# A graph network's end stage: where a batch's square roots and coefficient columns stand in the order of work

## The chip, the cores and the metric

The kernel runs on one core of a Trainium2 chip. Time is the device time of one execution in microseconds (us); three runs of the kernel before gave a median of 3684.73 us. The engines are named as in the profile: PE is TensorE, DVE is VectorE, ACT is ScalarE, POOL is GpSimd, SP is SyncE (here it only issues DMAs).

## The reference, cut to what matters

Two graph layers over 6250 nodes with 256 features and 106250 edges, each followed by a residual add and a layer norm. The change touches only what follows the last segment sum of the second layer:

```
def _layernorm(x, axis=-1, eps=1e-05):
    m = jnp.mean(x, axis=axis, keepdims=True)
    v = jnp.var(x, axis=axis, keepdims=True)
    return (x - m) / jnp.sqrt(v + eps)

h_agg = jax.ops.segment_sum(m, dst, num_segments=num_nodes)
h_out = clifford_linear(h_hc + h_agg, upd_w, upd_b)
...
x = _layernorm(x + _L1_gnn_ref(...), axis=-1)
```

## The kernel before, in words

The nodes stand in 49 blocks of 128 rows (one row to a partition, 256 features in the free dimension). Three long stages over the edges (sorting and gathering, the first layer's sums, the second layer's sums) take the first 3572 us or so; the change does not touch them. After the last edge group the **end stage** begins. It works block by block, and the 49 blocks make 7 batches of 7 (BN = 7, BATCHES = 7, numbered from 0), because the mean and the variance of a batch's seven blocks are handled together.

For one block b of batch g (j is its place in the batch, 0 to 6) the work goes over three engines:

- ACT stages the block's edge sums (L920), two blocks ahead of use, into one of two buffers.
- PE transposes them in two 128x128 pieces (L1791) into a single PSUM bank. It does this one block ahead: `turn(b + 1)` stands before the products of block b.
- ACT copies the transposed block out (L924). PE may neither multiply block b nor transpose block b + 1 before that copy.
- PE multiplies by the folded weights (L1803, four matmul records to a block) into the PSUM bank j of seven.
- DVE adds the bias part (L1448) and then the residual (L1451), which gives y1. Three buffers hold y1 for three batches.

After the seventh block of a batch, DVE takes the statistics: seven L1301, seven L1306, then L1309 adds epsilon and signals `eps1_added`. ACT makes the square roots (L928, function `root`), which wait for `eps1_added`. DVE then makes the reciprocals (L1463) and the shift column (L1465, function `coefficients1`), which signals `coef_ready`. With these ACT normalises each block (L936, function `normalise1`); for batch g - 2 that is woven into batch g, one block after each copied block. After a batch's seventh normalised block SP stores it (L508).

The order on each engine is written out by hand, without a planner; waits are on semaphores only. Two places matter here:

- On ACT, `root(g - 1)` stands after the seventh block of batch g (L952 and L953 in the listing), and the last normalising of batch 5 is a run of seven L936 after the loop, with the root of batch 6 behind it.
- On DVE, `coefficients1(g - 1)` stands behind the whole of `residual1(g)`, so behind batch g's statistics. And the first L936 of batch g on ACT waits for the coefficients of batch g - 2, made behind the statistics of batch g - 1.

The last batch is normalised by DVE itself: reciprocal (L1478), a wait until batch 4's store has landed (`out_stored[0]`), seven L1482, and SP's two last stores (L515 and L516).

Of the kernel before, what the change touches and what calls it, by code (L numbers as in the profile page):

```python
# [5 lines left out]
ALU = mybir.AluOpType  # L6
# [18 lines left out]
def build_gnn(nc, x, src, dst, edge_type, edge_weight, rel, msg_w, msg_b, upd_w, upd_b, gate_w, gate_b, out):  # L25
# [36 lines left out]
    SRC_FIRST = MASKS  # L62
    CHECK_AT = 36
    EPS = 1e-5
    B4 = 4
    CB = C // B4
    BN = max(d for d in range(1, 2 * UNROLL) if NB % d == 0)
    BATCHES = NB // BN
# [13 lines left out]
    with ExitStack() as ctx:  # L82
        def sb(name, shape, dt):
            return ctx.enter_context(nc.sbuf_tensor(name, shape, dt))

        def sem(name):
            return ctx.enter_context(nc.semaphore(name))
# [145 lines left out]
        mean_var = [sb(f"mean_var{q}", [P, 2 * BN], F32) for q in range(2)]  # L233
        under_root = [sb(f"under_root{q}", [P, 2 * BN], F32) for q in range(2)]
        roots = [sb(f"roots{q}", [P, 2 * BN], F32) for q in range(2)]
        rroots = [sb(f"rroots{q}", [P, 2 * BN], F32) for q in range(2)]
        shift = [sb(f"shift{q}", [P, BN], F32) for q in range(2)]
# [131 lines left out]
        coef_ready = sem("coef_ready")  # L369
# [31 lines left out]
        std_ready = sem("std_ready")  # L401
        rstd_ready = sem("rstd_ready")
# [10 lines left out]
        def columns(engine, table, first, n, most):  # L413

            _, values = nc.values_load_multi_w_load_instructions(  # L415
                table[0:1, ds(first, n)], engines=(engine,), min_val=0, max_val=most,
                skip_runtime_bounds_check_because="the tables hold only what most allows")
            return values
# [104 lines left out]
        def _(pool):  # L523
# [27 lines left out]
            for k in range(RK):  # L551
                pool.tensor_tensor(rel_out[0:RT, k * W1:k * W1 + C].rearrange("p (b c) -> p b c", b=B4),
                                   rel_sb[0:RT, k * C:(k + 1) * C].rearrange("p (b c) -> p b c", b=B4),
                                   gate_wb[0:RT, :].rearrange("p (c b) -> p b c", b=B4), ALU.mult).then_inc(gate_terms, 1)

# [74 lines left out]
        def _(act):  # L630
# [77 lines left out]
            def keep_forward(k, m, peel=False):  # L708
                g, q = k * DEEP + m, m % 2
                if peel:  # L710
                    stores = None if m < 2 else m // 2
                else:
                    stores = k * (DEEP // 2) + m // 2
                keep_early_rows(row_bank_forward, kept_forward, g, q, g + 1, stores, 0, IN_FORWARD[q])
# [56 lines left out]
            keep_forward(ROUNDS - 1, DEEP - 1)  # L771
            act.wait_ge(weights_in, 16 * (2 * B4 * B4 + 2))
            for m in range(2):
                for o, c in ((0, 3), (1, 2), (2, 3)):
                    p0, c0 = (o % 2) * CB, (2 * m + o // 2) * C + c * CB
                    act.mul(w_nat[p0:p0 + CB, c0:c0 + CB], w_nat[p0:p0 + CB, c0:c0 + CB], -1.0).then_inc(negated, 1)
            act.copy(upd_bias[:, :].rearrange("p (c b) -> p b c", b=B4),
                     bias_raw[:, :].rearrange("p (b c) -> p b c", b=B4)).then_inc(upd_bias_ready, 1)
# [139 lines left out]
            def stage(b):  # L918

                act.copy(staged[b % 2], acc1[:, b * W1:b * W1 + C]).then_inc(staged_ready, 1)  # L920

            def copy_turned(b):
                act.wait_ge(turned_done, b + 1)
                act.copy(turned[b % 2], turned_bank[:, 0:C]).then_inc(turned_copied, 1)  # L924

            def root(g):
                act.wait_ge(eps1_added, g + 1)
                act.activation(roots[g % 2][:, 0:BN], under_root[g % 2][:, 0:BN], ACT.Sqrt).then_inc(std_ready, 1)  # L928

            def normalise1(g, j):  # L930
                q = g % 2
                if j == 0:
                    act.wait_ge(coef_ready, BATCHES + g + 1)
                    if g >= 2:
                        act.wait_ge(out_stored[q], g // 2 * 16)
                y = act.activation(y_out[q][:, j * C:(j + 1) * C], y1[g % 3][:, j * C:(j + 1) * C], ACT.Identity,  # L936
                                   scale=rroots[q][:, j:j + 1], bias=shift[q][:, j:j + 1])
                if j == BN - 1:
                    y.then_inc(out_built, 1)
# [4 lines left out]
            for g in range(BATCHES):  # L944
                for j in range(BN):
                    b = g * BN + j
                    copy_turned(b)
                    if b + 2 < NB:
                        stage(b + 2)
                    if g >= 2:  # L950
                        normalise1(g - 2, j)
                if g:  # L952
                    root(g - 1)  # L953
            for j in range(BN):
                normalise1(BATCHES - 2, j)
            root(BATCHES - 1)
# [3 lines left out]
        def _(dve):  # L960
# [37 lines left out]
            for b in range(NB):  # L998
# [11 lines left out]
                if b == CHECK_AT + 2:  # L1010
# [14 lines left out]
                                          op0=ALU.mult, op1=ALU.add))  # L1025
# [4 lines left out]
                                          op0=ALU.mult, op1=ALU.add))  # L1030
            link(dve.tensor_tensor(starts[0:NBX, 6:7], starts[0:NBX, 5:6], starts[0:NBX, 1:2], ALU.add))
            link(dve.tensor_scalar(below_next, iota_t[0:NBX, :], starts[0:NBX, 6:7], None, ALU.is_lt))
            for k in range(3):
                link(dve.tensor_copy(start_bf[0:NBX, k:k + 1], starts[0:NBX, 0:1]))
                if k < 2:
                    link(dve.tensor_tensor(starts[0:NBX, 0:1], starts[0:NBX, 0:1], start_bf[0:NBX, k:k + 1], ALU.subtract))
            dve.scalar_tensor_tensor(out=in_block, in0=iota_t[0:NBX, :], scalar=starts[0:NBX, 5:6], in1=below_next,
                                     op0=ALU.is_ge, op1=ALU.mult).then_inc(table_sel, 1)
# [5 lines left out]
            for k in range(2):  # L1044
                sl = slice(k * TH, (k + 1) * TH)
                link(dve.scalar_tensor_tensor(out=off_f[:, sl], in0=iota_t[0:1, sl], scalar=float(P),
                                              in1=bank[5 + 2 * k][0:1, 0:TH], op0=ALU.mult, op1=ALU.add))
# [5 lines left out]
            with dve.If(unsorted > 0):  # L1053
# [10 lines left out]
                with dve.Fori(0, NB) as b:  # L1064
# [4 lines left out]
                                             op0=ALU.is_lt, op1=ALU.mult).then_inc(counted, 1)  # L1069
# [225 lines left out]
            def pairs_of(ap, k):  # L1295

                return ap.rearrange("p (j two) -> p j two", two=2)[:, :, k]

            def mean_and_var(y, q, n, under, stats_sem, var_sem, eps_sem):
                for j in range(BN):  # L1300
                    bn = dve.bn_stats(stats[:, 6 * j:6 * j + 6], y[:, j * C:(j + 1) * C])  # L1301
                bn.then_inc(stats_sem, 1)
                dve.wait_ge(stats_sem, n)
                dve.sem_inc(wait_holder, 1)
                for j in range(BN):
                    bn = dve.bn_aggr(mean_var[q][:, 2 * j:2 * j + 2], stats[:, 6 * j:6 * j + 6])  # L1306
                bn.then_inc(var_sem, 1)
                dve.wait_ge(var_sem, n)
                dve.tensor_scalar(under, pairs_of(mean_var[q], 1), EPS, None, ALU.add).then_inc(eps_sem, 1)  # L1309

# [127 lines left out]
            edges1(PAIRS - 1, last=True)  # L1438


            def residual1(g):
                if g >= 3:
                    dve.wait_ge(out_built, g - 2)
                for j in range(BN):
                    b = g * BN + j
                    p = b % 2
                    dve.wait_ge(linear_done, b + 1)
                    dve.scalar_tensor_tensor(out=agg_part[p], in0=msg_bias[:, :], scalar=acc1[:, b * W1 + C:b * W1 + C + 1],  # L1448
                                             in1=linear_bank[j][:, 0:C], op0=ALU.mult, op1=ALU.add).then_inc(agg_ready, 1)
                    dve.wait_ge(agg_ready, b + (BN + 1))  # L1450
                    y = dve.scalar_tensor_tensor(out=y1[g % 3][:, j * C:(j + 1) * C], in0=agg_part[p],  # L1451
                                                 scalar=dst_scale[:, b:b + 1], in1=nodes[:, b * C:(b + 1) * C],
                                                 op0=ALU.mult, op1=ALU.add)
                y.then_inc(y1_ready, 1)
                dve.wait_ge(y1_ready, g + 1)
                if g >= 2:
                    dve.wait_ge(out_built, g - 1)
                mean_and_var(y1[g % 3], g % 2, g + 1, under_root[g % 2][:, 0:BN], stats1_ready, var1_ready, eps1_added)

            def coefficients1(g):  # L1460
                q = g % 2
                dve.wait_ge(std_ready, g + 1)
                dve.reciprocal(rroots[q][:, 0:BN], roots[q][:, 0:BN]).then_inc(rstd_ready, 1)  # L1463
                dve.wait_ge(rstd_ready, g + 1)
                dve.scalar_tensor_tensor(out=shift[q][:, :], in0=pairs_of(mean_var[q], 0), scalar=-1.0,  # L1465
                                         in1=rroots[q][:, 0:BN], op0=ALU.mult, op1=ALU.mult).then_inc(coef_ready, 1)

            dve.wait_ge(rel_rows_ready, PAIRS * sum(BY_PE))
            dve.wait_ge(dst_scale_ready, 2)
            dve.wait_ge(nodes_ready, NB)  # L1470
            dve.sem_inc(agg_ready, BN)
            residual1(0)
            for g in range(1, BATCHES):
                residual1(g)
                coefficients1(g - 1)
            last, q = BATCHES - 1, (BATCHES - 1) % 2
            dve.wait_ge(std_ready, BATCHES)
            dve.reciprocal(rroots[q][:, 0:BN], roots[q][:, 0:BN]).then_inc(rstd_ready, 1)  # L1478
# [352 lines left out]
```

## Time and profile before

| | us |
|---|---|
| median of three runs (3683.57 to 3687.77) | 3684.73 |
| the profiled execution | 3683.32 |
| its span in the profile | 3681.5 |
| end stage, from the last edge group to the end of the span | about 110 |
| one batch of seven blocks, batches 2 to 6 | 13.4 to 15.2 |

Of the whole span PE is busy for 3010.4 us, DVE for 2636.5 and POOL for 2580.5, but these are averages over stages with different limits; for this change only the last 110 us count. In a timeline row the first number is the start, the second the busy time, and what stands in brackets is the idle time ahead and what ended it. A row with "x7" merges seven operations. Operations of one engine may overlap by about 0.1 us, since the next is issued before the last has drained, so the pace is read from one start to the next. PEclk is the granted clock as a share of the full 2.4 GHz.

### The profile page before, as it was taken

What the parts mean: (1) busy time and instruction counts of PE and PEld (TensorE: products, weight loads), DVE (VectorE), ACT (ScalarE), POOL (GpSimd) and SP (SyncE); (2) the same over time, 40 slices, a digit from 0 to 9 for tenths busy, and PEclk for the clock granted to TensorE, in tenths of its full rate; (3) what the DMA queues carried; (4) which work ended last, traced back from release to release, by engine and by line L of the source; (5) the groups of instructions that cost most, each with busy time, mean ns of one, the idle gap of its engine ahead of it and who ended that gap; (6) DMA issues with size and microseconds to landing.
All of it is one profiled execution on the core that took longest, in us unless ns stands there. A gap on an engine that the chain in (4) does not pass through costs nothing. (4 is left out here: it accounts for less than half of the span.)

```text
span 3681.5 us, 98704 instructions
## 1 busy us (share of the span) xinstructions
PE 3010.4 (82%) x23260; PEld 2486.5 (68%) x23261; DVE 2636.5 (72%) x9263; ACT 1485.0 (40%) x5473; POOL 2580.5 (70%) x2666
## 2 busy tenths in 40 slices
PE   7999999999999678788887887468888877777775
PEld 5988888888888566666666666346666655555554
DVE  7666666666665566667676666878888878778776
ACT  3655665665556444444444444621111111111114
POOL 2777777777777777777777777257777777777750
PEclk9999999999999999999999999789999999999998
DMA  5333333333322444444444444355656656556542
GB/s 143 109 104 104 105 106 105 106 106 105 105 103 98 130 142 143 142 141 143 142 142 143 142 143 142 109 158 173 180 172 181 176 174 181 172 175 183 173 134 70
DMA packets 375749, 506.45 MB, mean 138 GB/s; under 512 B 186608, under 2 KB 234296, under 8 KB 375596
## 3 DMA queue, kind: packets, MB, share of 16 engines
q0 software_dynamic: 98736, 234.36, 22.9%
q1 hardware_dynamic: 207465, 178.27, 16.5%
q10 hardware_dynamic: 69520, 93.50, 7.2%
q8 instruction: 10, 0.16, 0.0%
q14 instruction: 18, 0.15, 0.0%
HBM read 345.52 MB, written 160.33 MB: 137 GB/s over the span
## 5 line engine op out<-in xcount | busy, mean ns | idle before, releaser
L624 POOL DMA_INDIRECT ring<-scaled_nodes,gather_idx x880 | 860.0, 977 | 371.4 <-issue 284.6
L590 POOL DMA_INDIRECT rows_by_source<-ring,scatter_idx x880 | 867.2, 985 | 296.3 <-issue 219.3
L1584 PE MATMUL bank<-rel_parts,acc 125*128 125x258 bf16 x7920 | 961.9, 274 | 103.5 <-DVE acc L1154 103.5
L605 POOL DMA_INDIRECT ring<-in_x_dram,gather_idx x880 | 840.5, 955 | 285.6 <-issue 285.6
L1584 PEld LDWEIGHTS bank<-rel_parts,acc 125*128 125x128 bf16 x7920 | 756.5, 98 | 249.8 <-DVE acc L1154 144.9
L1759 PE MATMUL bank<-product,onehot_w 128*128 128x257 f32 x1760 | 499.7, 406 | 181.8 <-DVE product L1388 177.4
L1759 PEld LDWEIGHTS bank<-product,onehot_w 128*128 128x128 f32 x1760 | 290.8, 193 | 298.1 <-issue 199.0
L885 ACT CAST gather_idx<-records 128x4 int32 (+1 forms) x220 | 43.3, 197 | 970.7 <-DMA ring<-scaled_nodes,gather_idx 970.7
L1238 DVE TENSOR_TENSOR acc<-acc,bank 128x129 f32 x880 | 255.0, 290 | 246.2 <-PE bank L1647 159.1
L1726 PE MATMUL bank<-rel_parts,ring 125*128 125x257 bf16 x2640 | 376.7, 278 | 54.8 <-DVE ring L1376 54.7
L1402 DVE TENSOR_TENSOR acc<-acc,bank 128x257 f32 x880 | 368.1, 418 | 70.6 <-PE bank L1759 13.3
L1154 DVE TENSOR_SCALAR acc<-types_early,iota_type 125x256 bf16<-125x256 bf16 (+1 forms) x1760 | 363.9, 285 | 10.6 <-ACT types_early L694 7.7
L797 ACT ACTIVATE ring<-ring,weight 128x128 f32<-128x128 f32 x880 | 281.4, 390 | 215.0 <-DMA ring<-in_x_dram,gather_idx 196.9
L702 ACT COPY product<-bank 128x258 f32<-128x258 f32 x660 | 225.4, 376 | 323.8 <-PE bank L1584 316.5
L1726 PEld LDWEIGHTS bank<-rel_parts,ring 125*128 125x128 bf16 x2640 | 244.5, 99 | 156.3 <-DVE ring L1376 95.1
L1388 DVE TENSOR_TENSOR product<-ring 128x257 f32<-128x257 f32 x660 | 243.2, 424 | 140.9 <-DMA ring<-scaled_nodes,gather_idx 135.0
L1573 PE MATMUL bank<-ident,type_col 128*128 128x128 f32 x1320 | 250.9, 299 | 107.5 <-issue 55.8
L1656 PE MATMUL bank<-ring,product 128*128 128x129 f32 x2200 | 282.9, 275 | 0.0
L727 ACT ACTIVATE ring<-bank,weight 128x128 f32<-128x128 f32 x880 | 251.7, 369 | 75.0 <-PE bank L1593 43.7
L1573 PEld LDWEIGHTS bank<-ident,type_col 128*128 128x128 f32 x1320 | 181.7, 190 | 146.1 <-issue 78.8
L1647 PE MATMUL bank<-ring,onehot_w 128*128 128x129 f32 x1760 | 245.8, 282 | 26.7 <-ACT ring L797 23.9
L1656 PEld LDWEIGHTS bank<-ring,product 128*128 128x128 f32 x2200 | 264.1, 192 | 0.0
(220 smaller groups left out, 4208.0 us busy)
## 6 DMA issues: line engine op xcount, KB each, us to landing
ring<-early_relation_rows SPq DMA_DIRECT2D x220, 387.0 KB
ring<-rows_by_source SPq DMA_DIRECT2D x220, 325.0 KB
early_relation_rows<-product ACTq DMA_DIRECT2D x220, 258.0 KB
early_relation_rows<-product ACTq DMA_DIRECT2D x220, 129.0 KB
records<-edge_records SPq DMA_DIRECT2D x880, 2.0 KB
rows_by_source<-ring,scatter_idx POOLq DMA_INDIRECT x880
ring<-in_x_dram,gather_idx POOLq DMA_INDIRECT x880
ring<-scaled_nodes,gather_idx POOLq DMA_INDIRECT x880
```

Of the source, the lines that this page charges most:

```text
L590: pool.indirect_dma_start(row_dram, bass.IndirectOffsetOnAxis(ap=scatter_idx[m][:, s:s + 1], axis=0), out_rows[m][:, s * W0:(s + 1) * W0], ...
L605: pool.indirect_dma_start(xg[q][:, s * H:(s + 1) * H], None, x_halves, bass.IndirectOffsetOnAxis(ap=gather_idx[q][:, s:s + 1], axis=0)).th ...
L624: pool.indirect_dma_start(hg[q][:, s * W1:(s + 1) * W1], None, h_dram, bass.IndirectOffsetOnAxis(ap=gather_idx[q][:, s:s + 1], axis=0)).th ...
L797: scaled = act.mul(xs[q][:, s * W0:s * W0 + H], xg[q][:, s * H:(s + 1) * H], weight[q][:, s:s + 1])
L1154: eq = dve.tensor_scalar(early_onehot[q][:, k * num * P:(k + 1) * num * P], types_early[0:RT, 0:num * P], iota_type[0:RT, k:k + 1], None, ...
L1238: dve.tensor_tensor(here, here, sum_bank[q][s], ALU.add).then_inc(acc0_added, 1)
L1402: dve.tensor_tensor(here, here, bank[s % SUM_BANKS][:, 0:C + 1], ALU.add).then_inc(acc1_added, 1)
L1573: mm = pe.matmul(spread[:, t * P:(t + 1) * P], type_col[q][:, t:t + 1].broadcast_to([P, P]), ident[:, :], start=True, stop=True)
L1584: mm = pe.matmul(banks[t][:, 0:W1], early_onehot[q][:, c0:c0 + P], rel_part[part][:, k * W1:(k + 1) * W1], start=(part == 0 and k == 0), s ...
L1656: mm = pe.matmul(run_bank[q], run_onehot[q][:, j * P:(j + 1) * P], run_rows[q][:, j * W0:j * W0 + H + 1], start=(j == 0), stop=(j == RUN - 1))
L1726: mm = pe.matmul(row_bank[q][t][:, 0:C + 1], type_onehot[q][:, c0:c0 + P], rel_part[part][:, k * W1:k * W1 + C + 1], start=(part == 0 and ...
L1759: pe.matmul(bank[s % SUM_BANKS][:, 0:C + 1], onehot_w[q][:, s * P:(s + 1) * P], product[q][:, s * W1:s * W1 + C + 1], start=True, stop=Tru ...
```

## The change

On ACT, `root(g - 1)` moves from behind the seventh block of batch g to behind the third (j = 2). On DVE, `coefficients1(g - 1)` moves from behind batch g's statistics to behind the fifth block (j = 4). No operation is added or removed; the waits of the moved operations move with them.

```diff
--- before.py
+++ after.py
@@ -62,6 +62,7 @@
     SRC_FIRST = MASKS
     CHECK_AT = 36
     EPS = 1e-5
+    ROOT_AT, COEFFICIENTS_AT = 2, 4
     B4 = 4
     CB = C // B4
     BN = max(d for d in range(1, 2 * UNROLL) if NB % d == 0)
@@ -949,8 +950,8 @@
                         stage(b + 2)
                     if g >= 2:
                         normalise1(g - 2, j)
-                if g:
-                    root(g - 1)
+                    if g and j == ROOT_AT:
+                        root(g - 1)
             for j in range(BN):
                 normalise1(BATCHES - 2, j)
             root(BATCHES - 1)
@@ -1438,6 +1439,14 @@
             edges1(PAIRS - 1, last=True)
 
 
+            def coefficients1(g):
+                q = g % 2
+                dve.wait_ge(std_ready, g + 1)
+                dve.reciprocal(rroots[q][:, 0:BN], roots[q][:, 0:BN]).then_inc(rstd_ready, 1)
+                dve.wait_ge(rstd_ready, g + 1)
+                dve.scalar_tensor_tensor(out=shift[q][:, :], in0=pairs_of(mean_var[q], 0), scalar=-1.0,
+                                         in1=rroots[q][:, 0:BN], op0=ALU.mult, op1=ALU.mult).then_inc(coef_ready, 1)
+
             def residual1(g):
                 if g >= 3:
                     dve.wait_ge(out_built, g - 2)
@@ -1451,28 +1460,20 @@
                     y = dve.scalar_tensor_tensor(out=y1[g % 3][:, j * C:(j + 1) * C], in0=agg_part[p],
                                                  scalar=dst_scale[:, b:b + 1], in1=nodes[:, b * C:(b + 1) * C],
                                                  op0=ALU.mult, op1=ALU.add)
+                    if g and j == COEFFICIENTS_AT:
+                        coefficients1(g - 1)
                 y.then_inc(y1_ready, 1)
                 dve.wait_ge(y1_ready, g + 1)
                 if g >= 2:
                     dve.wait_ge(out_built, g - 1)
                 mean_and_var(y1[g % 3], g % 2, g + 1, under_root[g % 2][:, 0:BN], stats1_ready, var1_ready, eps1_added)
 
-            def coefficients1(g):
-                q = g % 2
-                dve.wait_ge(std_ready, g + 1)
-                dve.reciprocal(rroots[q][:, 0:BN], roots[q][:, 0:BN]).then_inc(rstd_ready, 1)
-                dve.wait_ge(rstd_ready, g + 1)
-                dve.scalar_tensor_tensor(out=shift[q][:, :], in0=pairs_of(mean_var[q], 0), scalar=-1.0,
-                                         in1=rroots[q][:, 0:BN], op0=ALU.mult, op1=ALU.mult).then_inc(coef_ready, 1)
-
             dve.wait_ge(rel_rows_ready, PAIRS * sum(BY_PE))
             dve.wait_ge(dst_scale_ready, 2)
             dve.wait_ge(nodes_ready, NB)
             dve.sem_inc(agg_ready, BN)
-            residual1(0)
-            for g in range(1, BATCHES):
+            for g in range(BATCHES):
                 residual1(g)
-                coefficients1(g - 1)
             last, q = BATCHES - 1, (BATCHES - 1) % 2
             dve.wait_ge(std_ready, BATCHES)
             dve.reciprocal(rroots[q][:, 0:BN], roots[q][:, 0:BN]).then_inc(rstd_ready, 1)
```

## Rows read from the trace of the kernel before

**Rows 1.** The page of the kernel before: its first line.

```profile
span 3681.5 us, 98704 instructions
```

**Rows 2.** Busy time by stretch, end stage; each stretch begins with a batch's first VectorE operation.

```profile
core 0: us, PE busy (x) PEld busy (x) DVE busy (x) ACT busy (x) POOL busy (x), PEclk, DMA share, GB/s
3587.36:3597.40 10.04, 4.37 (x25) 3.45 (x23) 9.54 (x33) 2.14 (x7) 0.00 (x0) 0.83 0.00 0
3597.40:3612.60 15.20, 10.55 (x42) 8.42 (x42) 10.07 (x32) 8.11 (x22) 0.00 (x0) 0.78 0.18 61
...
3626.69:3640.80 14.11, 9.46 (x42) 7.58 (x42) 10.10 (x33) 7.91 (x22) 0.00 (x0) 0.88 0.20 67
...
3654.79:3668.22 13.43, 7.88 (x34) 6.42 (x34) 9.80 (x31) 6.94 (x18) 0.00 (x0) 0.87 0.20 69
```

**Rows 3.** Waits from 3572 us to the end: total us, times, longest us.

```profile
ACT acc L936 <- DVE shift L1465: 31.7, 6, 7.0
...
DVE rroots L1478 <- ACT roots L928: 3.7, 1, 3.7
```

**Rows 4.** Timeline of VectorE in batch 1: start us, us, engine, line, operation.

```profile
3587.36 0.47 DVE L1448 SCALAR_TENSOR_TENSOR product<-msg_bias,acc,bank 128x256 f32<-128x256 f32 x1
...
3593.86 2.38 DVE L1301 BATCH_NORM_STATS2 stats<-ring 128x6 f32<-128x256 f32 x7
...
3597.01 0.17 DVE L1309 TENSOR_SCALAR under_root<-mean_var 128x7 f32<-128x7 f32 x1
3597.09 0.19 DVE L1463 RECIPROCAL rroots<-roots 128x7 f32<-128x7 f32 x1
...
3597.40 0.47 DVE L1448 SCALAR_TENSOR_TENSOR product<-msg_bias,acc,bank 128x256 f32<-128x256 f32 x1
```

**Rows 5.** Timeline of ScalarE, end of batch 3 and head of batch 4.

```profile
3621.24 0.20 ACT L928 ACTIVATE roots<-under_root 128x7 f32<-128x7 f32 x1
...
3626.80 0.60 ACT L936 ACTIVATE acc<-acc,shift,rroots 128x256 f32<-128x256 f32 x1 [4.80 <-DVE shift L1465]
```

**Rows 6.** Timeline of TensorE, heads of batches 2 and 4: the transposes, a pair to a block.

```profile
3600.67 0.64 PE L1791 MATMUL bank<-ident,product 128*128 128x128 f32 x2
...
3602.81 0.63 PE L1791 MATMUL bank<-ident,product 128*128 128x128 f32 x2
...
3627.80 0.41 PE L1791 MATMUL bank<-ident,product 128*128 128x128 f32 x2 [4.64 <-ACT onehot_w L924]
...
3629.72 0.63 PE L1791 MATMUL bank<-ident,product 128*128 128x128 f32 x2
...
3631.68 0.38 PE L1791 MATMUL bank<-ident,product 128*128 128x128 f32 x2
...
3632.76 0.38 PE L1791 MATMUL bank<-ident,product 128*128 128x128 f32 x2
```

**Rows 7.** Timeline of TensorE in the edge loop: work after idle gaps of about 2 us.

```profile
2569.01 1.20 PE L1759 MATMUL bank<-product,onehot_w 128*128 128x257 f32 x4 [2.38 <-DVE product L1388]
...
2863.44 2.06 PE L1759 MATMUL bank<-product,onehot_w 128*128 128x257 f32 x4 [2.54 <-DVE product L1388]
...
3461.86 1.13 PE L1759 MATMUL bank<-product,onehot_w 128*128 128x257 f32 x4 [1.90 <-DVE product L1388]
```

**Rows 8.** Timeline of all engines, the tail after the last batch's statistics.

```profile
3668.05 0.17 DVE L1309 TENSOR_SCALAR under_root<-mean_var 128x7 f32<-128x7 f32 x1
...
3668.56 3.55 ACT L936 ACTIVATE acc<-acc,shift,rroots 128x256 f32<-128x256 f32 x7 [5.50 <-DVE shift L1465]
...
3672.24 0.20 DVE L1478 RECIPROCAL rroots<-roots 128x7 f32<-128x7 f32 x1 [3.71 <-ACT roots L928]
3672.47 2.35 DVE L1482 TENSOR_SCALAR acc<-ring,mean_var,rroots 128x256 f32<-128x256 f32 x7
3674.85 0.32 SPq L515 DMA_DIRECT2D out_dram<-acc  x1
```

**Rows 9.** DMA issues: KB each, median us from issue to landing.

```profile
out_dram<-acc SPq DMA_DIRECT2D x6, 896.0 KB, 4.1
```

## The prediction

> **What bounds the kernel now.** I read the profile from the end backwards: first the busy time by stretch, one stretch to a batch, then the waits of the last 110 us, then the timelines of the engines around one batch. The span is 3681.5 us [rows 1], the same execution took 3683.32 us, and the three runs have their median at 3684.73, so 1.4 us above the profiled one. Everything before 3572 us is untouched by the change, instruction for instruction.
>
> In the end stage a batch takes 15.20 us, then three times about 14.1, and 13.43 at last [rows 2]. Batch 1 took only 10.04. In batch 1 DVE was busy 9.54 of 10.04 us, in the others about 10.1 of 14.1; PE about 9.5 and ACT 7.9. So no engine is full: they wait for each other in turn. The waits say where: ACT's first normalising of a batch (L936) waited for the shift column six times, 31.7 us in total [rows 3]. While ACT stands there, it copies no transposed block, so PE is idle too (4.64 us at the head of batch 4 [rows 6]); when PE comes back, its clock falls to half. So the loop is: DVE finishes statistics of batch g - 1, makes the columns of g - 2, ACT moves, PE moves, and DVE has only one block in store and waits for PE. It runs at DVE's statistics plus PE's seven blocks, one after the other.
>
> **The change part by part.**
>
> *1. The columns leave the batch head.* What is normalised in batch g then needs columns that DVE made in the middle of batch g - 1. ACT no longer stops at the head of a batch. It stops at the moved root instead, behind the third block: root(g - 1) needs the statistics of g - 1. When it stands there, PE has three blocks of batch g ready, and DVE goes from its statistics straight into these. Is that store enough? Let R be the end of L1309, that is, the release of the root. DVE starts its first block at R - 0.1 (3597.01 + 0.17 against the operation that follows 0.08 after it starts [rows 4]). Its pace without waits is (3593.86 - 3587.36)/7 = 0.93 us a block, so it wants the fourth block at R + 2.7. On the other side, at the head of batch 4 PE started 1.00 us after ACT's L936 [rows 5, 6], of which L936 itself held ACT for some 0.5; with the root (0.20 us [rows 5]) in its place PE starts at about R + 0.65. A block takes PE 1.08 us at full clock (3631.68 to 3632.76 [rows 6]), and its result is ready about 0.2 after the next transposes begin: the fourth block at R + 1.9, the fifth at R + 3.0, the sixth at R + 4.1. All are ahead of DVE. So **DVE becomes the bound**.
>
> *2. The price of the columns at the new place.* L1463 starts at 3597.09 and the next block at 3597.40: 0.31 us [rows 4]. They are moved, not added. DVE's cycle of a batch is then what batch 1 showed with the columns in it: 3597.40 - 3587.36 = 10.04 us, with no wait for PE. The bounds: 0.1 less if a pipe gap closes, 0.15 more if the reciprocal has to drain behind L1451. The root is far ahead (at R + 0.2, while DVE asks at R + 4.5), so this wait costs nothing; were it late, all of the batch's last two blocks and its statistics would be queued behind it.
>
> *3. Sum of the stage at full clock.* Batch 1 starts at 3587.36 as now, since the three blocks it has in store are made before ACT stops. Five batches later batch 6 starts at 3587.36 + 5 x 10.04 = 3637.6. Its blocks, columns and statistics take 6.50 + 0.31 + (3597.01 - 3593.86 = 3.15) + 0.17 = 10.1, so R of batch 6 is 3647.7. Before it was 3668.05 + 0.17 = 3668.2 [rows 8]. That is **20.5 us** off.
>
> *4. ACT and the columns, the other way round.* ACT wants the first column of batch g - 2 one block after its copy of batch g's first block. Counted from R of the batch before, it copies the fifth block at about R + 1.2 and goes on at PE's 1.08: the next batch's first at R + 4.5, and wants the columns at R + 5.0. DVE has them at R - 0.1 + 5 x 0.93 + 0.3 = R + 4.9. That is close, but ACT has slack: seven blocks take PE 7.6 us of a 10.04 us cycle. Cost nothing; without that cover it would be a few tenths a batch.
>
> *5. PE's clock.* At 10.04 us a cycle and 7.8 us from PE's first transposes to its last product, PE is idle for about 2.3 us a batch, at the root. What the trace shows of such gaps: after 1.90 us the products ran at full clock (four in 1.13 us); after 2.38 the first ran at full clock (1.20) and the clock fell during the next; after 2.54 four took 2.06 us, half clock (1.2 GHz) [rows 7]. There are six gaps of 1.8 to 1.92 with no drop, and three of 2.38 to 2.54, all with one. 2.3 us is nearest to the latter, so I take a drop. It lasts about two blocks: 1.92 us and 1.96 us instead of 1.08 after the resume at 3627.80 [rows 6]. Then the fifth block is ready at R + 0.65 + 1.92 + 1.96 + 0.2 = R + 4.7, and DVE wants it at R + 3.6: **1.2 us** a drop (other resumes here give 0.9 to 2.3). But a drop heals itself: PE is then busy for 9.4 us of a cycle of 11.2, the gap is 1.8 us, and at 1.8 to 1.9 the clock stayed. So every second batch, 3 of the 6 gaps: 3.6 us back. The bounds are none (0) and all six (7.2).
>
> [...]
>
> *6. The tail.* Now, after the last statistics, ACT normalises batch 5 (seven L936, from 3668.56 for 3.55 us), then makes the last root, and DVE's L1482 start at 3672.47, 4.25 us after R [rows 8]. After the change the columns of batch 5 are ready at the fifth block of batch 6 (R of batch 5 + 4.9), ACT has finished the seven by about + 8.5, and the last R comes at + 10.1. The root follows at once: 0.03 + 0.20 + 0.23 = 0.5 us from R to L1482. That is **3.8 us** off. What is late next would be the store of batch 4, which L1482 waits for: it is issued when ACT has done batch 6's seventh block, at about + 4.3, and lands 4.1 us later [rows 9], at + 8.4, ahead of + 10.6. On SP the two stores stay in order. The last two stores and the wait for them stay as they are, 6.7 us from 3674.85 to the end of the span; they no longer run right behind batch 5's store, which may give some tenths that I leave out.
>
> *The sum:* 20.5 - 3.6 + 3.8 = **20.7 us** off. Against its own execution that gives 3683.3 - 20.7 = 3662.6, against the median 3684.7 - 20.7 = **3664.0**, which I predict.
>
> **The rivals.**
>
> *A. The clock holds through all gaps* (at most one drop). For it: the gap is 0.1 us shorter than the shortest that fell, and the work around it is denser than in the edge loop. Against it: three of three there. 20.5 + 3.8 = 24.3 off: 3660.4.
>
> *B. Every resume is slow.* For it: before the change every batch from 2 on starts so. Against it: those gaps were 4.64 us and more. 20.5 - 7.2 + 3.8 = 17.1 off: 3667.6.
>
> *C. PE becomes the bound at half clock throughout, and the kernel is slower than before.* The place: with no long run of full work, the clock might never come back between the roots. At half clock a block takes 2.14 us (3600.67 to 3602.81 [rows 6]). The 39 blocks from the eleventh on, from 3588.1, end at 3671.6; add about 1.1 for DVE's last block and 3.3 for the statistics: R at 3676.0, 7.8 later than now, less the 3.8 of the tail: 4.0 us slower, 3688.7. It decides once the mean block takes over 14.1/7 = 2.0 us. Against it: after each resume in this trace the clock was back within about three blocks, and PE has more work per us after the change, not less.
>
> *D. The change does only half of what it says:* ACT misses the columns at each head (point 4 is 0.1 us close) and stands there again, with DVE short of blocks behind it. For it: the small margin. Against it: the 2.3 us of slack behind ACT. With half the stage's gain and the tail: 10.3 + 3.8 = 14.1 off: 3670.6.
>
> **How the numbers follow.** Drops in every second gap or so, as in the sum, 0.45; A 0.27; B 0.18; C 0.03; D 0.07. The range leaves out C and most of D: its lower end is A less 0.15 x 6 for a pipe gap and about 1 us for the scatter of the median: 3658.5; its upper end is B plus 6 x 0.15 and up to 2 us of scatter (the runs before reach from 3683.57 to 3687.77): 3670.5. A measurement of this kernel can tell about 0.2%, 7.4 us, from no change. The sum, A, B and D lie beyond it (14 us and more); C lies within it, at + 0.1%. So faster 0.96, same 0.03, slower 0.01.
>
> **What would show it.** Right: first L1448 of a batch to the next in 10.0 to 11.3 us, alternating; DVE busy over 90% from 3587 us on; ACT's longest wait at L928 for L1309, not at L936; PE's gaps near 2.3 and 1.8 us with PEclk falling after the longer ones; the seven L936 of batch 5 ended before the last L1309; 0.5 us from there to L1482. Wrong: waits of DVE's L1448 for L1803 in every batch with a pace of 2.1 us on PE (C), ACT waiting at L936 for the shift column (D), a wait of L1482 for a store (point 6).

## The result, and the profile after

The changed kernel took 3658.99 us in the median (four runs, 3655.74 to 3660.17) against 3684.7 before: a ratio of 0.9928, 95% interval 0.991 to 0.9945. That is 25.7 us off where 20.7 were forecast (3664.0, range 3658.5 to 3670.5). The median lies just inside the range's lower end; the ratio times the median before gives 3658.2, just outside it. The direction was right, the size too small. The profiled execution took 3659.01 us, 24.3 less than the one of before, and 24.3 is what rival A said (the clock holds through all gaps).

First the page's first line, then busy time by stretch, from each batch's first VectorE operation to the next one's (the last stretch ends with the release of the last root); columns as in [rows 2]. Lines have moved: L1448 is now L1457, L1451 L1460, L1309 L1310, L928 L929, L936 L937, L1791 L1792, L1803 L1804; the moved reciprocal and shift are L1445 and L1447, the tail's L1478 and L1482 are L1479 and L1483.

```profile
span 3657.2 us, 98704 instructions
```

```profile
3587.37:3597.41 10.04, 7.78 (x42) 6.44 (x42) 9.54 (x33) 6.15 (x18) 0.00 (x0) 1.00 0.01 2
...
3607.44:3617.63 10.19, 7.78 (x42) 6.30 (x42) 9.66 (x32) 7.67 (x22) 0.00 (x0) 1.00 0.27 90
...
3637.72:3647.85 10.13, 4.31 (x22) 3.37 (x22) 9.64 (x32) 7.51 (x18) 0.00 (x0) 1.00 0.32 108
```

A cycle of about 14.1 us has become one of 10.04, with DVE busy for 9.5 of it. The granted clock is 1.00 in each stretch, against 0.78 to 0.88 in [rows 2].

The waits from 3568 us on (total us, times, longest us) show that ACT's wait has moved from the normalising of [rows 3] to the root, and that it is shorter in sum (16.0 us for 31.7); DVE's one wait for the products, 2.9 us, is the very first block:

```profile
ACT roots L929 <- DVE under_root L1310: 16.0, 7, 2.5
...
PE bank L1792 <- ACT onehot_w L925: 13.7, 7, 2.4
...
DVE product L1457 <- PE bank L1804: 2.9, 1, 2.9
...
ACT acc L937 <- DVE shift L1447: 0.8, 1, 0.8
```

DVE's timeline in batch 1, the counterpart of [rows 4], with the moved pair between the fifth and the sixth block, and DVE's tail, the counterpart of [rows 8]:

```profile
3587.37 0.47 DVE L1457 SCALAR_TENSOR_TENSOR product<-msg_bias,acc,bank 128x256 f32<-128x256 f32 x1
...
3591.93 0.19 DVE L1445 RECIPROCAL rroots<-roots 128x7 f32<-128x7 f32 x1
3592.16 0.17 DVE L1447 SCALAR_TENSOR_TENSOR shift<-mean_var,rroots 128x7 f32<-128x7 f32 x1
3592.24 0.47 DVE L1457 SCALAR_TENSOR_TENSOR product<-msg_bias,acc,bank 128x256 f32<-128x256 f32 x1
...
3597.33 0.17 DVE L1310 TENSOR_SCALAR under_root<-mean_var 128x7 f32<-128x7 f32 x1
...
3647.68 0.17 DVE L1310 TENSOR_SCALAR under_root<-mean_var 128x7 f32<-128x7 f32 x1
3648.12 0.20 DVE L1479 RECIPROCAL rroots<-roots 128x7 f32<-128x7 f32 x1 [0.27 <-ACT roots L929]
3648.36 2.35 DVE L1483 TENSOR_SCALAR acc<-ring,mean_var,rroots 128x256 f32<-128x256 f32 x7
```

The pair costs 3592.24 - 3591.93 = 0.31 us. From the last L1310 to L1483 it is 0.68 us, before it was 4.42 [rows 8].

PE's timeline, transposes only: the gap at the root, and the pace behind it.

```profile
3598.14 0.41 PE L1792 MATMUL bank<-ident,product 128*128 128x128 f32 x2 [2.26 <-ACT onehot_w L925]
...
3599.25 0.38 PE L1792 MATMUL bank<-ident,product 128*128 128x128 f32 x2
...
3618.37 0.41 PE L1792 MATMUL bank<-ident,product 128*128 128x128 f32 x2 [2.41 <-ACT onehot_w L925]
...
3619.48 0.38 PE L1792 MATMUL bank<-ident,product 128*128 128x128 f32 x2
```

Gaps of 2.26 and 2.41 us, and a block in 1.11 us behind both: full clock. None of the six fell.

**Where the 24.3 us went.** The last add of the edge loop started at 3573.32 instead of 3571.53 (1.8 later), but batch 0's statistics end at the same time, since PE's clock was full at the head of batch 0 this time (1.8 back). From the first L1310 to the last it is 3647.68 - 3587.29 = 60.4 us, before 3668.05 - 3587.28 = 80.8: 20.4 off. The tail up to the last normalising: 3.7. From there to the end of the span 8.8 us instead of 9.0: 0.2. That the total meets rival A's 24.3 so exactly is in part luck: it needs the two 1.8 to cancel, and neither was in the sum.

The edge loop's last add wanders between executions of kernels that don't differ there: it starts anywhere from 3567.3 to 3577.1 in the traces of this study. So below I judge by the time from the first to the last L1310, the operation that releases a batch's root. It is called **the stage**, and it holds six cycles.

### The profile page after: what moved, and what is told of

It reads as the page before. It is cut to its first block, busy times and chain, and to the rows that moved or that the text cites. A ratio compares the mean times of both kernels' runs of the same rounds, so it can differ in the third digit from the quotient of the medians.

```text
span 3657.2 us, 98704 instructions
## 1 busy us (share of the span) xinstructions
PE 2995.6 (82%) x23260; PEld 2475.8 (68%) x23261; DVE 2640.3 (72%) x9263; ACT 1481.8 (41%) x5473; POOL 2581.1 (71%) x2666
## 4 chain that ended last, share of the span: by engine, by line
issue 23%; DMA 23%; POOL 19%; SPq 17%; DVE 13%; PE 2%; DVEq 2%; ACT 1%; POOLq 0%; ACTq 0%
POOL ring L606 16%; DMA ring<-scaled_nodes,gather_idx 16%; SPq L465 9%; SPq L416 6%; DMA records<-edge_records 6%; DVE product L1389 4%; POOL rows_by_source L591 2%; DVE acc L1403 1%; DVE product L1394 1%; SPq L452 1%; DVE ring L1377 1%; DMA rows_by_source<-ring,scatter_idx 1%; DVE stats L1302 1%; PE bank L1585 1%; POOL ring L625 1%
## 5 line engine op out<-in xcount | busy, mean ns | idle before, releaser
L728 ACT ACTIVATE ring<-bank,weight 128x128 f32<-128x128 f32 x880 | 251.0, 368 | 73.5 <-PE bank L1594 50.2
```

## The experiments

**1. The root alone, and the columns alone.**

```
e1: in residual1, without "if g and j == COEFFICIENTS_AT: coefficients1(g - 1)";
    coefficients1(g - 1) again behind residual1(g)
e2: -                    if g and j == ROOT_AT:
    -                        root(g - 1)
    +                if g:
    +                    root(g - 1)
```

> Root at the third block, columns back behind the batch's statistics. Theory M (the columns' place alone carries the gain of the stage; the root only has to be made before DVE asks): ACT waits at L936's counterpart for the shift column at each batch head as before, cycles of about 14.1 us, last seven normalisings again behind the last statistics: 3683 to 3686, no change from before. Rival N (each of the two moves brings a part): 3665 to 3678.

Measured: 3682.42, ratio 0.9998 (0.9988 to 1.0007). The stage took 80.8 us, as before to 0.1 us. The waits from 3570 us on:

```profile
ACT acc L937 <- DVE shift L1447: 30.2, 6, 5.6
...
ACT roots L929 <- DVE under_root L1310: 2.4, 1, 2.4
```

The root moved, and its only effect is that ACT's first wait is split in two.

> Columns at the fifth block, root back behind the seventh. Theory M: once ACT is not stopped at the batch head by late columns, it reaches the root of batch g - 1 at about 3.3 us after that batch's L1309, and DVE asks for it 4.5 us after; so DVE never waits, cycles stay at 10.0 us and the time is that of the changed kernel, 3657 to 3661, with ACT's and PE's idle time moved to the batch head. Rival N: DVE stands at the fifth block until ACT has done the seventh, with two blocks and the statistics queued behind it; cycles of 12 us and more, 3670 to 3680.

Measured: 3656.32, ratio 0.9927 (0.9911 to 0.9944), the stage 60.4 us, like the changed kernel. The waits from 3570 us on hold no wait of DVE for a root but the last:

```profile
ACT acc L937 <- DVE shift L1447: 11.6, 6, 3.3
...
DVE rroots L1479 <- ACT roots L929: 0.3, 1, 0.3
```

So theory M holds: **the columns' place carries the whole gain; the root's move brings nothing that can be measured.** The late root is still made before DVE asks for it. There is one more thing in this trace: PE's clock fell behind two of its gaps, and the cycles stayed at 10.04 us all the same. The gap now stands at the batch head, when PE's work is further ahead of DVE, so the half-clock blocks are hidden (DVE asks for the block begun at 3617.82 only after its L1310 at 3621.79):

```profile
3617.82 0.41 PE L1792 MATMUL bank<-ident,product 128*128 128x128 f32 x2 [2.41 <-ACT onehot_w L925]
```

(the next pairs of transposes follow after 1.50 and 2.13 us; DVE's L1310 comes 10.05 us after the one before). So the root's place does matter for one thing: in this trace two drops cost nothing, while in e9 below, with the root at the third block, two drops cost 2.3 us. One trace of each is all there is on that.

**2. The tail.**

```
e3: -                    if g and j == COEFFICIENTS_AT:
    +                    if 0 < g < BATCHES - 1 and j == COEFFICIENTS_AT:
    ...
    +            coefficients1(BATCHES - 2)      (behind the loop over residual1)
```

> As the changed kernel, but the columns of batch 5 alone are made behind the statistics of batch 6. Both theories: the seven normalisings of batch 5 fall back between the last statistics and the last root, and cost 3.8 us: 3.8 above the changed kernel (3662.8), stage cycles unchanged. If the tail was hidden anyway (by the store of batch 4, for instance): under 1 us above it.

Measured: 3662.71, ratio 0.9945 (0.9927 to 0.9963). From the last L1310 to the last normalising it is 3651.97 - 3647.55 = 4.42 us, to the hundredth what it was before the change, so the tail is worth 3.74. The expectation of unchanged cycles failed in two of six: they took 11.24 and 10.97 us. Each stands behind a gap after which PE went at half clock, though the gaps (2.27 and 2.25 us) are as long as those of the changed kernel. The first of them and the gap behind it (the transposes' line has moved to L1793):

```profile
3595.87 0.41 PE L1793 MATMUL bank<-ident,product 128*128 128x128 f32 x2 [2.27 <-ACT onehot_w L925]
...
3607.12 0.41 PE L1793 MATMUL bank<-ident,product 128*128 128x128 f32 x2 [1.78 <-ACT onehot_w L925]
```

Behind 3595.87 the next two pairs follow after 1.82 and 2.06 us, not 1.11 and 1.09; the cycle is 1.20 us longer, and the next gap has shrunk to 1.78 and holds. That is what point 5 of the prediction describes, one drop and its healing. The second drop, in the last batch, cost 0.93.

**3. How much slack ACT has.**

```
e4: -    ROOT_AT, COEFFICIENTS_AT = 2, 4
    +    ROOT_AT, COEFFICIENTS_AT = 2, 6
```

> Columns behind the seventh block, ahead of the statistics. They are then made about 1.6 us after ACT wants them at the batch head. Theory of slack (point 4 of the prediction): ACT stands there 1.6 us and that much less at the root; DVE has its blocks in store, cycles 10.0 us, time equal to the changed kernel within 1 us (3658 to 3660). Rival D (no slack: a late column costs in full): 6 x 1.6 = 10 us more, 3669.

Measured: 3656.66, ratio 0.993 (0.9911 to 0.9948). The stage took 59.8 us, 0.1 us a cycle less than the changed kernel, though ACT waited for the columns six times:

```profile
ACT acc L937 <- DVE shift L1447: 11.0, 6, 2.6
```

A late column costs nothing up to here, and rival D is out: the close margin of point 4 did not matter.

**4. How many blocks the root leaves in store, and what the clock adds.**

```
e5:  -    ROOT_AT, COEFFICIENTS_AT = 2, 4
     +    ROOT_AT, COEFFICIENTS_AT = 0, 4
e12: e5, and on PE ahead of turn(b + 1):
     +                if b % BN == 1 and b // BN >= 1:
     +                    pe.wait_ge(agg_ready, b + 1)
     +                    for _ in range(7):
     +                        pe.matmul(linear_bank[b % BN][:, C:2 * C], ident[:, :], both_t[:, 0:C], start=True, stop=True)
```

> Root behind the first block, columns at the fifth. Only one block is in store when the statistics end. By the prediction's reckoning DVE wants the second block at R + 0.8 and has it at R + 1.9, then goes at PE's pace: cycle 10.0 + 1.6 = 11.6 us and PE's gap 3.8 us. Clock theory K1 (a gap well beyond 3 us drops the clock): 1.7 to 2 us more in each, 3676 to 3681 in all. K2 (clock holds through such gaps when the work around is dense): 3668 to 3670.

Measured: 3677.96, ratio 0.999 (0.998 to 1.0): nearly all of the gain is gone. DVE's cycles are 14.34, 13.51, 13.55, 14.11, 13.40 and 13.37 us. PE stood still for 3.94 to 4.09 us each time, and each time its clock fell (transposes, one batch):

```profile
3587.53 0.66 PE L1792 MATMUL bank<-ident,product 128*128 128x128 f32 x2 [3.96 <-ACT onehot_w L925]
3589.69 0.64 PE L1792 MATMUL bank<-ident,product 128*128 128x128 f32 x2
3591.82 0.63 PE L1792 MATMUL bank<-ident,product 128*128 128x128 f32 x2
3593.41 0.38 PE L1792 MATMUL bank<-ident,product 128*128 128x128 f32 x2
```

> Root behind the first block, as in the earlier run, with seven idle products (3.0 us) in PE's gap of 3.9 us. Theory: the price of that place is 1.6 us a batch in store and the rest clock; with the clock held the cycle is 11.6 us instead of 13.4 to 14.3, and six of them bring the time to 3668 to 3670. Rival (the wait's place alone costs it): cycles stay above 13 us.

Measured: 3672.37, ratio 0.9971 (0.9962 to 0.998). With the gap filled, the clock held behind all six, and the cycles are 11.7 us but for one of 11.9; 11.6 was worked out. Two of them, DVE's timeline:

```profile
3581.37 0.17 DVE L1310 TENSOR_SCALAR under_root<-mean_var 128x7 f32<-128x7 f32 x1
3593.11 0.17 DVE L1310 TENSOR_SCALAR under_root<-mean_var 128x7 f32<-128x7 f32 x1
3604.85 0.17 DVE L1310 TENSOR_SCALAR under_root<-mean_var 128x7 f32<-128x7 f32 x1
```

So of what a root behind the first block costs (82.3 - 60.4 = 21.9 us of stage), 10.1 is the missing store (70.5 - 60.4) and 11.8 the clock (82.3 - 70.5). The clocked time shows only part of it: it scattered from 3661.5 to 3677.8, more than any other run here, and its median stands above the 3668 to 3670 expected; only the cycles of the one profiled execution are settled.

**5. Stall and clock in the kernel before.**

```
e11: the kernel before, and on PE ahead of turn(b + 1):
     +                if b % BN == 1 and b // BN >= 2:
     +                    pe.wait_ge(agg_ready, b + 1)
     +                    for _ in range(9):
     +                        pe.matmul(linear_bank[b % BN][:, C:2 * C], ident[:, :], both_t[:, 0:C], start=True, stop=True)
```

> The kernel before with nine idle products (3.9 us, results unused, into the unused half of a PSUM bank) in PE's gap of 4.64 us at the head of batches 2 to 6, so that the clock holds. It splits the stage's 20.4 us into stall and clock. Theory: after a held gap the last L1448 comes 6.7 us after PE's first transposes instead of 8.3 to 9.5, so 1.6 to 2.8 us a batch, 8 to 9 us in all: 12 us of the gain is then the stall alone. Rival (the clock cost nothing, since DVE's statistics hide it): under 2 us.

Measured: 3675.16, ratio 0.9973 (0.9964 to 0.9983), the stage 73.5 us instead of 80.8: 7.2 off, where 8 to 9 were expected; the rival's "under 2" is out. Behind a filled gap (the 18 records are the idle products) the clock holds:

```profile
3607.18 4.05 PE L1801 MATMUL bank<-both_t,ident 128*128 128x256 f32 x18
3611.98 0.41 PE L1791 MATMUL bank<-ident,product 128*128 128x128 f32 x2 [0.76 <-ACT onehot_w L924]
...
3613.10 0.38 PE L1791 MATMUL bank<-ident,product 128*128 128x128 f32 x2
```

The cycles are 12.4 to 12.5 us in batches 3 to 5, where they were 14.0 to 14.1. In batch 2 the gap had been 6.79 us, longer than the fill; 2.9 us were left, the clock fell, and it took 14.10 (15.19 before). So the 20.4 us of the stage split into at least 7.2 of clock and at most 13.2 of stall.

**6. When does the clock fall?**

```
e6, e7: ahead of mean_and_var, with counts (0, 1, 2, 3, 4, 6, 0) and (6, 4, 3, 2, 1, 0, 0):
    +                for j in range((0, 1, 2, 3, 4, 6, 0)[g]):      (e7: its own counts)
    +                    dve.bn_stats(spare[:, 6 * j:6 * j + 6], y1[g % 3][:, j * C:(j + 1) * C])
```

> The changed kernel with 0, 1, 2, 3, 4, 6 and 0 more statistics operations (0.34 us each, results unused) ahead of the statistics of batches 0 to 6: PE's gaps become about 1.8, 2.6, 3.0, 3.3, 3.6 and 4.3 us amid dense work. K1: a gap counts with the sparse work around it (the edge loop's 2.38 us gaps had another 0.32 us idle and 0.41 us of work ahead, some 3.1 us), so here drops begin at 3.0 us or a little more: none at 1.8 and 2.6, one each at 3.3, 3.6, 4.3; 5.5 us of added work plus 3 to 4 times 1.2: 3668 to 3670. Rival K3 (a matter of chance at any gap over 2 us): a drop at 2.6 too, or none at some longer one.

> The same with 6, 4, 3, 2, 1, 0, 0 operations: gaps of about 3.8, 3.6, 3.3, 3.0, 2.6 and 2.3 us. It tells length from place in the stage. K1: drops at the first three, none at 2.6 and 2.3, time as in the run with rising gaps. K3: drops where the length does not explain them.

Measured, one execution each: 3662.61 and 3661.99 us. Both are lower than expected, since fewer drops came than expected and both edge loops ended early (3569.2 and 3567.3). With rising length, two gaps out of e6:

```profile
3605.03 0.41 PE L1795 MATMUL bank<-ident,product 128*128 128x128 f32 x2 [2.91 <-ACT onehot_w L926]
3606.14 0.38 PE L1795 MATMUL bank<-ident,product 128*128 128x128 f32 x2
...
3616.43 0.41 PE L1795 MATMUL bank<-ident,product 128*128 128x128 f32 x2 [3.62 <-ACT onehot_w L926]
3618.16 0.63 PE L1795 MATMUL bank<-ident,product 128*128 128x128 f32 x2
```

and two out of e7:

```profile
3598.09 0.41 PE L1795 MATMUL bank<-ident,product 128*128 128x128 f32 x2 [3.10 <-ACT onehot_w L926]
3599.20 0.38 PE L1795 MATMUL bank<-ident,product 128*128 128x128 f32 x2
...
3609.10 0.41 PE L1795 MATMUL bank<-ident,product 128*128 128x128 f32 x2 [3.24 <-ACT onehot_w L926]
3610.54 0.64 PE L1795 MATMUL bank<-ident,product 128*128 128x128 f32 x2
```

Theory K1 wanted a drop from about 3.0 us on. There is one behind 3.24, 3.62, 3.74 and 4.22 us, none behind 3.09 and 3.10. Below 3 us no gap of these two runs fell (2.91, 2.60, 2.59, 2.43, 2.26), but in e3 one of 2.27 and one of 2.25 did. So length alone does not decide between 2.2 and 3.2 us. To see whether the kernel's order of work does, the changed kernel ran again, unchanged:

> The changed kernel once more, for its scatter and for a second look at the clock. Theory K3 as it now stands (after gaps of 2.2 to 2.6 us the clock falls in some cases and holds in others of the same length, 4 of 15 so far): none to three of the five gaps of 2.2 to 2.4 us followed by a pace of 2.1 us, each such cycle 11.2 us instead of 10.04. If the drops seen so far hung on the other kernels' order of work: none. Time 3656 to 3661.

Measured: 3659.58, ratio 0.9936 (0.9923 to 0.9948). Its profiled execution was the slowest of its five, 3666.78. In it the same gaps, in the same kernel, fell twice:

```profile
3603.62 0.41 PE L1792 MATMUL bank<-ident,product 128*128 128x128 f32 x2 [2.26 <-ACT onehot_w L925]
...
3605.48 0.64 PE L1792 MATMUL bank<-ident,product 128*128 128x128 f32 x2
...
3614.87 0.41 PE L1792 MATMUL bank<-ident,product 128*128 128x128 f32 x2 [1.78 <-ACT onehot_w L925]
```

The cycles with a drop took 11.24 and 11.09 us, the others 10.05 (10.19 once), and the gap after the first drop was 1.78 and held. Counted over all traces of this stage: gaps of 2.2 to 2.6 us amid dense work, 6 drops in 19; 2.9 to 3.24 us, 2 in 5 (3.24, and the 2.9 left in e11); 3.6 us and more, every one. So within this range neither the length nor the kernel's order of work decides alone, which is what K3 said; from 3.6 us on the clock always fell, which is against K3's "any gap". The two drops also account for this execution: 7.8 us above the first one, of which 3.7 is a later end of the edge loop (3577.07), 1.7 batch 0, with about two blocks at half clock, and 2.3 the two drops.

The edge loops of the fourteen traces hold many more gaps, and there the clock falls more readily. After a gap of 2.38 to 2.67 us it was below full within 3.5 us of the resume in 37 of 42 cases; in the end stage it was 1 of 7 at that length. After a gap of 1.7 to 1.95 us it was 21 of 100 there, and none of eight (1.78 and 1.79 us) in the end stage. So where the gap stands counts as well as how long it is. A short burst just ahead (0.41 us of work behind another idle 0.32) is not what makes the edge loop different: with it 32 of 36 fell, without it 5 of 6. What does is not shown.

**7. A version that beats both kernels.**

```
e8:                    dve.scalar_tensor_tensor(out=agg_part[p], ...).then_inc(agg_ready, 1)
    +                    if j:
    +                        dve.wait_ge(y1_ready, b)
    +                        dve.bn_stats(stats[:, 6 * (j - 1):6 * j], y1[g % 3][:, (j - 1) * C:j * C])
                         dve.wait_ge(agg_ready, b + (BN + 1))
                         ...
    (y1_ready is counted by block, the seventh bn_stats stands behind the loop)
e10: e8, last batch: DVE builds blocks 0 to 3 (tensor_scalar), ACT blocks 6, 5, 4 (activation with shift),
     SP stores block 6's rows when ACT has built them, the rest when all are built
```

> The changed kernel with the statistics of block j - 1 (L1302) issued between the bias and the residual of block j, so that they fill the 0.11 us that the residual waits behind its own bias operation, and DVE's idle time in batch 0, where PE sets the pace of 1.08 us. If DVE's chain bounds the stage as found: 0.7 us less in each batch from 1 on and about 1.5 in batch 0, some 5 to 6 us below the changed kernel: 3653 to 3654. If the gap between the two operations is not a wait that other work can fill: no less than 3658.

Measured: **3649.26** (five runs, 3648.11 to 3650.86), ratio 0.991 (0.9896 to 0.9924). The cycle is 9.28 us instead of 10.04. DVE's timeline, two blocks: each operation starts 0.33 to 0.39 after the one before.

```profile
3593.57 0.48 DVE L1457 SCALAR_TENSOR_TENSOR product<-msg_bias,acc,bank 128x256 f32<-128x256 f32 x1
3593.96 0.42 DVE L1461 BATCH_NORM_STATS2 stats<-acc 128x6 f32<-128x256 f32 x1
3594.30 0.47 DVE L1463 SCALAR_TENSOR_TENSOR acc<-product,dst_scale,nodes 128x256 f32<-128x256 f32 x1
3594.68 0.48 DVE L1457 SCALAR_TENSOR_TENSOR product<-msg_bias,acc,bank 128x256 f32<-128x256 f32 x1
```

In the changed kernel the residual starts 0.51 us behind its own bias operation, and a block takes 0.91; with the statistics operation between them a block takes 1.11. So a statistics operation costs 0.20 us there instead of about 0.33 behind the loop, 0.13 less: the 0.11 of waiting that it fills, and a little more. Six of the seven are moved between (a batch's first block has none), and six times 0.13 is the 0.76 of a cycle. Batch 0, from the last add of the edge loop to its L1310, takes 12.4 us instead of 14.0. Six cycles and batch 0 together: 6.3 us, against 5 to 6 expected. The rest of the 9.7 us between the two medians lies in the edge loop, whose last add came 3.5 us earlier in this trace. The weaving also takes the clock out of play: PE waits 0.9 us at most, and the granted clock was 1.00 from 3574 to 3636 us.

> The woven kernel, with the last batch's normalising shared: four blocks on DVE, three on ACT (which needs the shift column first, 0.25 us), and the last block's rows stored as soon as ACT has built them. DVE's seven L1483 take 2.35 us; the longer of the two shares should end after 1.9 us: 0.5 us below the woven kernel in the trace, from the last L1310's counterpart to the end of the span; too little for the clocked time to tell. If the end hangs on the store's landing alone: no change.

Measured: 3650.58, ratio 0.9912 (0.9899 to 0.9925), no gain; 0.5 us were expected in the trace. The last values are built earlier, ACT's last at 3647.21 + 1.58 = 3648.8, 2.3 us after the last L1310's counterpart ends, against 2.9 in e8; but the stores took longer to land, and from the last L1310's counterpart to the end of the span it is 9.9 us, against 9.5 in e8. DMA over the last stretch (last column GB/s):

```profile
3650.00:3651.00 1.00, 0.00 (x0) 0.00 (x0) 0.00 (x0) 0.00 (x0) 0.00 (x0) 0.50 0.93 180
3651.00:3652.00 1.00, 0.00 (x0) 0.00 (x0) 0.00 (x0) 0.00 (x0) 0.00 (x0) 0.50 0.86 158
```

With a DMA share (the column before it) of 0.9 these 2 us move half of what e8's last store moved at a share of 1.0 (345 and 353 GB/s). Batch 5's store is now closer to the last one; whether it is the cause was not tried.

## Why the prediction was right, and where it was wrong

- *What bounds the stage (opening, point 1):* right. The loop was DVE's columns, ACT, PE, DVE; e1 keeps it and keeps the time, e2 breaks it and has the gain. That three blocks in store are enough and one is not, is shown by e5 and e12 (11.7 us against 11.6 worked out).
- *Point 2, price of the columns:* right, 0.31 us; cycle 10.04 as read from batch 1 of the kernel before.
- *Point 3, the stage at full clock:* 20.5 forecast, 20.4 measured.
- *Point 4, ACT's margin:* right that it costs nothing, and with more slack than the text gave it (e4).
- *Point 5, the clock: this is the step that failed.* The sum took a drop behind every second gap, 3.6 us back. The profiled execution had none, and e9's had two, 2.3 us. The size of a drop (1.2 us forecast; 1.20 and 0.93 in e3, 1.20 and 1.05 in e9) and its healing (next gap 1.8 us, held) were right. Wrong was how often. I read nine gaps of the trace before as a rule by length: six of 1.8 to 1.92 us with no drop, three of 2.38 to 2.54 all with one. Two things were wrong with that. First, the clock was judged by the first matmuls behind each gap. Behind three of the six short ones (1.81, 1.83 and one of the two of 1.92 us) the clock fell too, 1 to 2 us after the resume, so the trace held no clean border. Here a group of four products takes 1.13 us right behind the gap and 1.92 when it comes again 2.5 us later:

```profile
2442.32 1.13 PE L1759 MATMUL bank<-product,onehot_w 128*128 128x257 f32 x4 [1.83 <-DVE product L1388]
...
2444.84 1.92 PE L1759 MATMUL bank<-product,onehot_w 128*128 128x257 f32 x4
```

  Second, I carried it over to the end stage. In the edge loops gaps of 2.38 to 2.67 us do bring a drop nearly always (37 of 42), in the end stage gaps of 2.2 to 2.6 us do in 6 of 19. Why the two places differ stays open.
- *Point 6, the tail:* 3.8 forecast, 3.7 measured, and shown by itself in e3. The last stores gained 0.2.
- So the sum without the 3.6 is 24.3 off, which is the profiled difference. The remaining 1.4 to the medians' difference (25.7) is that the kernel before was profiled 1.4 below its median and the changed one at its median. That part is scatter and not a mechanism: in e9 the same two kernels, measured anew, lie 22.6 us apart (3659.58 against 3682.16), and the forecast's 20.7 is 1.9 short of that.
- *The Trainium skill's* page "TensorE: Matmul & The Clock Gate", section "HAM oscillation — how this bites in real kernels", tells of a kernel in which a wait of some 3 to 5 us comes back with every tile and each burst behind it runs at half clock. This case's trace agrees for gaps of that length: the clock fell in the kernel before (gaps of 4.64 and 6.79 us) and in e5 (3.94 to 4.09 us) each time; at the short end of the page's waits, two gaps of 3.09 and 3.10 us in e6 and e7 held. The changed kernel's gaps of 1.8 to 2.4 us are shorter than the page's waits, so it neither forecasts a drop at each of them nor is contradicted by there being none.
- *The root's half of the change* I had taken as needed, since ACT "stops at the moved root instead". It does, but that stop is not what frees anything: e2 has it at the batch head and is as fast.

## What to carry to other kernels

Where engines hand work round in a loop, look for the wait that stands in front of the feeder, here ACT's copy for PE, and ask only that its input be made one round early; moving the other steps may bring nothing, so try each alone. A stall that idles TensorE can be paid twice: of 20.4 us here at least 7.2 were half clock behind the stall, and filling the gap with idle products shows the share in one run. And a rule read from gaps in one stage need not hold in another: look at the granted clock for some microseconds behind each gap, and count a rate for each stage. Last, a step that follows its own input on VectorE leaves a slot for an independent operation.

## What the runs showed of the hardware that was not expected

- The clock's fall is not fixed by the gap's length: one kernel, the same gaps of 2.2 to 2.4 us, no drop in one execution and two in the next. In the end stage there was a drop every time from 3.6 us on and none behind the eight gaps of 1.78 and 1.79 us; in the edge loops gaps of 1.7 to 1.95 us had one in 21 of 100 cases.
- The fall can come late: behind the gap of 1.83 us above, PE ran at full clock for more than a microsecond first.
- A VectorE operation that waits for the one just ahead starts 0.51 us after it, an independent one 0.38 to 0.40 (128x256, f32). The Trainium skill's page "VectorE: DVE Perf Modes", section "The DRAIN you can't avoid", reports that eight copies took the same time with a semaphore behind each as with one behind the last, so that it costs nothing extra. The runs here differ where the next operation waits on it: 0.11 us for a wait on the operation right ahead, and nothing when another stands between.
- The time from the program's start to the end of an edge loop that no experiment touches varied by some 10 us (3567.3 to 3577.1), more than most effects of this study; only stretches of the trace tell those apart.
